# Cross-attention over 6,272 context rows on one core: TensorE and GpSimd loops written out, and queries projected two heads ahead

## The edit

- TensorE's loop over blocks 1 to 5, and GpSimd's, become straight code.
- In block 0 the queries of head h+2 are projected in slot h, not those of head h+1; both first heads are projected ahead of the first slot. Loads of the wq stages, ScalarE's high parts, VectorE's rotation products and GpSimd's sums and low parts are put in the matching order, and the weight split for slot h+2 on ScalarE goes to the head of slot h.
- SyncE asks for block 1's context in one run after slot 5; the loads of w1, w2, the sparse mask and wo in the last block are asked for at other slots, and wo's first piece becomes two.
- In the last unit of a block VectorE makes the masked minimum of the first score half ahead of the context splits of tiles 4, 5 and 6.
- VectorE's clearing of its running state moves to the start.

Hunks that only rename tiles or shift counters are left out.

```diff
@@ -380,38 +381,33 @@
             for h in range(HKV):
+                if h + 3 < HKV:
+                    for r in range(3):
+                        load_stage(3 * (h + 3) + r)
                 if h == HKV - 2:
-                    load_ctx(1, 6)
-                    sp.wait_ge(w_hi_ready, HKV)
-                    sp.wait_ge(w_lo_ready, HKV)
-                    for t in range(2):
-                        load_ctx(1, t)
+                    load_rope(1)
                 if h == HKV - 1:
...
                     turn_probs(h, i)
-                if h + 3 < HKV:
-                    load_stage(3 * (h + 3))
-                if 1 <= h < HKV - 2:
-                    for r in range(2):
-                        load_stage(3 * (h + 2) + 1 + r)
-                if h == HKV - 2:
-                    load_rope(1)
+                if h == HKV - 3:
+                    sp.wait_ge(w_hi_ready, HKV)
+                    sp.wait_ge(w_lo_ready, HKV)
                     sp.wait_ge(q_projected, 2 * HKV)
-                    for t in range(2, 6):
+                    for t in range(KT):
                         load_ctx(1, t)
...
                 for h in range(HKV):
+                    if h == HKV - 2:
+                        load_rope(b + 1)
                     if h == HKV - 1:
...
                         load_ctx(b + 1, t)
-                    if h == HKV - 2:
-                        load_rope(b + 1)
@@ -424,21 +420,24 @@
             sp.wait_ge(ctx_lo_ready, KT * NB)
-            load_wo(0)
-            for h in range(HKV * (NB - 1), HKV * NB):
-                if h == HKV * NB - 2:
+            for h in range(HKV):
+                for i in range(2):
+                    turn_probs(HKV * (NB - 1) + h, i)
+                if h < 2:
+                    load_wo(h)
+                elif h == 2:
+                    sp.wait_ge(k_projected, 16 * NB - 8)
+                    sp.dma_start(w1_sb, A["w1"].rearrange("(c p) n -> p c n", p=P)).then_inc(w12_loaded, 16)
+                elif h == 3:
+                    sp.dma_start(w2t_sb, A["w2t"].rearrange("(c p) n -> p c n", p=P)).then_inc(w12_loaded, 16)
+                elif h < 6:
+                    sp.wait_ge(v_projected, 16 * NB - 8)
+                    load_wo(h - 2)
+                elif h == 6:
                     sp.wait_ge(k_projected, 16 * NB)
-                    sp.dma_start(w1_sb[:, :, :], A["w1"].rearrange("(c p) n -> p c n", p=P)).then_inc(w12_loaded, 16)
-                    sp.dma_start(w2t_sb[:, :, :], A["w2t"].rearrange("(c p) n -> p c n", p=P)).then_inc(w12_loaded, 16)
-                    sp.dma_start(smask_sb[:, :, :], A["smask"].rearrange("(c p) n -> p c n", p=P)
-                                 ).then_inc(smask_loaded, 16)
-                    sp.wait_ge(v_projected, 16 * NB - 4)
-                    load_wo(1)
-                    load_wo(2)
-                for i in range(2):
-                    turn_probs(h, i)
+                    sp.dma_start(smask_sb, A["smask"].rearrange("(c p) n -> p c n", p=P)).then_inc(smask_loaded, 16)
             sp.wait_ge(v_projected, 16 * NB)
-            for i in range(3, WO_PARTS):
+            for i in range(4, WO_PARTS):
                 load_wo(i)
@@ -556,14 +555,14 @@
                 need(pe, acc_scaled, h - 1)
-                if isinstance(b, int) and b == 0:
-                    pe.wait_ge(q_products, h + 1)
+                if b == 0:
+                    pe.wait_ge(q_products, min(h + 2, HKV))
                 pe_spread(pe, h - 1, psn, pg, fac)
...
             fill(0)
-            if isinstance(b, int) and b == 0 and h < HKV - 1:
+            if b == 0 and h + 2 < HKV:
                 need(pe, acc_scaled, h)
-                pe_project_q(pe, h + 1)
+                pe_project_q(pe, h + 2)
             pe_scores(pe, b, g, s, 1)
@@ -599,12 +598,12 @@
-            for i in range(2):
+            for i in range(3):
                 pe_project_k(pe, 0, 0, i)
...
             pe_project_q(pe, 0)
-            for i in range(2, 4):
-                pe_project_k(pe, 0, 0, i)
+            pe_project_k(pe, 0, 0, 3)
+            pe_project_q(pe, 1)
@@ -612,7 +611,7 @@
             pe_block(0, first=True)
-            with pe.Fori(1, NB - 1) as b:
+            for b in range(1, NB - 1):
                 pe_block(b)
@@ -755,11 +754,11 @@
             w_hi(1)
-            for i in range(2):
+            for i in range(3):
                 act_k_hi(act, 0, 0, i)
             q_hi(0)
-            for i in range(2, 4):
-                act_k_hi(act, 0, 0, i)
+            act_k_hi(act, 0, 0, 3)
+            q_hi(1)
@@ -778,6 +777,8 @@
                 split_ctx(1, 6)
+                if start and h + 2 < HKV:
+                    w_hi(h + 2)
                 if prev:
@@ -788,12 +789,10 @@
                 act_plane(act, b, g, s, 1)
-                if start and h + 2 < HKV:
-                    w_hi(h + 2)
                 if s == 0:
-                    if start:
-                        q_hi(h + 1)
                     act_v_hi(act, b, g, 1)
+                    if start and h + 2 < HKV:
+                        q_hi(h + 2)
                     split_ctx(0, 0, 1)
@@ -802,9 +801,9 @@
                     keys(0)
-                    if start and h + 1 < HKV:
-                        q_hi(h + 1)
                     keys(1)
+                    if start and h + 2 < HKV:
+                        q_hi(h + 2)
                     act_pt(act, h, 0)
@@ -889,32 +888,35 @@
             rotate(0, 0, 1)
-            rotate_q(0)
             w_lo(1)
             rotate(0, 0, 2)
+            rotate_q(0)
             rotate(0, 0, 3)
-            for g in range(UNITS):
-                rotate_q(2 * g + 1)
-                nb, ng = (0, g + 1) if g < UNITS - 1 else (1, 0)
-                if g < UNITS - 1:
+            rotate_q(1)
+            def pool_unit(b, g):
+                first = b == 0 and g < UNITS - 1
+                nb, ng = (b, g + 1) if g < UNITS - 1 else (b + 1, 0)
+                if first:
                     w_lo(2 * g + 2)
-                rotate(nb, ng, 0)
-                if g < UNITS - 1:
+                if (b, g) != (0, 0):
+                    rotate(b, g, 3)
+                if first:
                     rotate_q(2 * g + 2)
-                rotate(nb, ng, 1)
-                if g < UNITS - 1:
                     w_lo(2 * g + 3)
+                if nb == NB:
+                    return
+                for i in range(2):
+                    rotate(nb, ng, i)
+                if first:
+                    rotate_q(2 * g + 3)
                 rotate(nb, ng, 2)
-                rotate(nb, ng, 3)
-            with pool.Fori(1, NB - 1) as b:
+            for b in range(NB):
                 for g in range(UNITS):
-                    for i in range(4):
-                        rotate(b + 1 if g == UNITS - 1 else b, (g + 1) % UNITS, i)
-            for g in range(UNITS - 1):
-                for i in range(4):
-                    rotate(NB - 1, g + 1, i)
+                    pool_unit(b, g)
             for at in (DVE_VAR2, DVE_VAR3, DVE_MS):
@@ -1078,6 +1080,9 @@
+            step(nc.vector.memset(n_run[:, 1, :], 3.0e38), wait=False)
+            step(nc.vector.memset(l_run[:, :], 0.0), wait=False)
+            nc.vector.memset(acc[:, :, :].rearrange("p h n -> p (h n)"), 0.0).then_inc(acc_cleared, 1)
             dve.wait_ge(x_loaded, 16)
@@ -1091,13 +1096,11 @@
             k_rope(0, 0, 1)
+            k_rope(0, 0, 2)
             q_rope(0)
-            k_rope(0, 0, 2)
-            step(nc.vector.memset(n_run[:, 1, :], 3.0e38))
-            step(nc.vector.memset(l_run[:, :], 0.0), DVE_MIX)
-            nc.vector.memset(acc[:, :, :].rearrange("p h n -> p (h n)"), 0.0).then_inc(acc_cleared, 1)
+            k_rope(0, 0, 3)
+            q_rope(1)
             dve.wait_ge(acc_cleared, 1)
-            k_rope(0, 0, 3)
@@ -1125,8 +1128,8 @@
                     acc_scale(h - 1, ph)
-                split_ctx(1, 6)
                 mask_scores(b, g, s, 0)
+                split_ctx(1, 4, 5, 6)
                 if s == 0:
@@ -1139,8 +1142,8 @@
                 plane_low(b, g, s, 1)
-                if b == 0 and h + 1 < HKV:
-                    q_rope(h + 1)
+                if b == 0 and h + 2 < HKV:
+                    q_rope(h + 2)
                 keep_sums(h, g, s)
@@ -1150,7 +1153,6 @@
                     fill(3)
-                    split_ctx(0, 4, 5)
                 else:
```

More of the change, by code:

```diff
@@ L143, in perceiver @@
         stage = [place(f"stage{i}", [P, DC, SC], F32, a) for i, a in enumerate(STAGE_AT)]
[L145 to L148, removed]
+        wk_f = [place("wk_f_hi", [P, DC, HKV * DH], F32, R_WK_HI), place("wk_f_lo", [P, DC, HKV * DH], F32, R_WK_LO)]
+        w1_sb, w2t_sb = (w[:, :, 0:D] for w in wk_f)
+        smask_sb, mixw = (w[:, :, D:2 * D] for w in wk_f)
         wo_v = [place("wo_v_hi", [P, DC, 2, D], F32, R_WV_HI), place("wo_v_lo", [P, DC, 2, D], F32, R_WV_LO)]
```

(9 more changed lines are left out.)

## The program it belongs to

```python
# layer 1: cross-attention
q = (layernorm(x) @ wq), 32 heads of 128;  k, v = (ctx @ wk), (ctx @ wv), 8 heads of 128
q = rope(q, 0..63);  k = rope(k, 0..6271)
attn = softmax(q @ k.T / sqrt(128) + mask, axis=-1)
x = x + (attn @ v) @ wo
# layer 2: masked linear product
x = x + gelu(layernorm(x) @ ((w1 @ w2.T) * sparse_mask) + b2)
# layer 3: four streams of 128, mixed by a 4 x 4 matrix from 50 Sinkhorn iterations
x = x + stream_mix(layernorm(x), W_res, W_pre, W_post, gate, W_branch)
```

## The kernel as it stood

| | before |
|---|---|
| median of 3 runs | 1118.73 us |
| the profiled execution's own time | 1120.43 us |
| its span | 1118.6 us |
| mean granted TensorE clock | 0.932 |
| TensorE (PE) busy | 972.7 us, 87% |
| TensorE weight load (PEld) busy | 901.6 us, 81% |
| VectorE (DVE) busy | 740.8 us, 66% |
| ScalarE (ACT) busy | 599.3 us, 54% |
| GpSimd (POOL) busy | 324.4 us, 29% |

### One profiled run, no edit

The page is one execution under the profiler, slowest core; times in us unless marked ns, Lnnn a source line. Parts: engine busy times, 40 slices in busy tenths (PEclk is TensorE's granted clock), DMA queues, the critical chain, the costliest instruction groups (busy, mean ns, idle before and its releaser), DMA issues. The chain is left out here.

```text
span 1118.6 us, 17294 instructions
## 1 busy us (share of the span) xinstructions
PE 972.7 (87%) x6152; PEld 901.6 (81%) x6152; DVE 740.8 (66%) x1449; ACT 599.3 (54%) x971; POOL 324.4 (29%) x268
## 2 busy tenths in 40 slices
PE   5989897999998999799998999989999999899100
PEld 5888887899987999699997999879998999756100
DVE  5554554877784777667776777847777777531787
ACT  3544434766675667557675666746666666530100
POOL 3341423333322333222333333223332322200200
PEclk9988989899999999999998999989999999999655
DMA  9243435344343432434343443434335432860000
GB/s 288 63 106 87 107 99 153 74 91 94 67 106 64 104 76 50 101 70 92 71 99 56 101 94 67 96 73 84 81 63 143 92 61 55 238 198 1 0 0 5
DMA packets 253193, 99.86 MB, mean 89 GB/s; under 512 B 206832, under 2 KB 244592, under 8 KB 253104
## 3 DMA queue, kind: packets, MB, share of 16 engines
q1 hardware_dynamic: 253104, 98.64, 38.7%
HBM read 47.11 MB, written 0.13 MB: 42 GB/s over the span
## 5 line engine op out<-in xcount | busy, mean ns | idle before, releaser
L876 POOL TENSOR_TENSOR rc<-rc,rs 128x448 f32<-128x448 f32 x112 | 130.7, 1167 | 427.6 <-DVE rs L1024 427.3
L454 PE MATMUL p_kv<-wv_hi,ct_hi 128*128 128x256 f32 x784 | 226.3, 289 | 2.8 <-POOL wv_lo L859 2.8
L455 PE MATMUL p_kv<-wv_lo,ct_hi 128*128 128x256 f32 x784 | 225.7, 288 | 0.0
L456 PE MATMUL p_kv<-wv_hi,ct_lo 128*128 128x256 f32 x784 | 225.1, 287 | 0.0
L881 POOL TENSOR_TENSOR kt_lo<-rc,kt_hi 128x448 fp32r<-128x448 f32 x112 | 152.6, 1362 | 173.8 <-ACT kt_hi L708 173.8
L1039 DVE SCALAR_TENSOR_TENSOR planes<-scores,planes 128x896 f16<-128x896 f32 x112 | 125.6, 1121 | 83.5 <-ACT planes L734 82.7
L454 PE MATMUL p_kv<-ct_hi,wk_hi 128*128 128x448 f32 x448 | 167.8, 375 | 12.0 <-DVE ct_lo L993 10.6
L1055 DVE CUSTOM_DVE_ANT_0 scores<-p_s,mask_sb,n_run 128x896 f32<-128x896 f32 x112 | 128.6, 1148 | 69.5 <-PE p_s L456 66.5
L455 PE MATMUL p_kv<-ct_lo,wk_hi 128*128 128x448 f32 x448 | 166.1, 371 | 0.0
L456 PE MATMUL p_kv<-ct_hi,wk_lo 128*128 128x448 f32 x448 | 165.9, 370 | 0.0
L454 PEld LDWEIGHTS p_kv<-wv_hi,ct_hi 128*128 128x128 f32 x784 | 154.6, 197 | 4.6 <-issue 4.1
(11 more groups left out here) (142 smaller groups left out, 1797.2 us busy)
## 6 DMA issues: line engine op xcount, KB each, us to landing
ctx_raw<-in_ctxT SPq DMA_DIRECT2D x49, 256.0 KB, 4.2
stage<-in_wq SPq DMA_DIRECT2D x16, 512.0 KB, 5.7
cos_sb<-in_cosT SPq DMA_DIRECT2D x7, 448.0 KB, 4.5
sin_sb<-in_sinT SPq DMA_DIRECT2D x7, 448.0 KB, 4.6
mask_sb<-in_mask SPq DMA_DIRECT2D x14, 224.0 KB, 3.7
wo_ct<-in_wo SPq DMA_DIRECT2D x1, 2304.0 KB, 15.0
stage<-in_wk SPq DMA_DIRECT2D x4, 512.0 KB, 3.8
stage<-in_wv SPq DMA_DIRECT2D x4, 512.0 KB, 3.6
```

What stands on the lines that cost most here:

```text
L454: nc.tensor.matmul(out, w_hi, x_hi, start=start, stop=False)
L455: nc.tensor.matmul(out, w_hi, x_lo, start=False, stop=False)
L456: return nc.tensor.matmul(out, w_lo, x_hi, start=False, stop=stop)
L876: nc.gpsimd.tensor_tensor(rc[:, i % 2, 0:HB], rc[:, i % 2, 0:HB], rs[:, i % 2, 0:HB], ALU.add).then_inc(k_rotated, 1)
```

## Expected

TensorE was taken to bound the kernel from about 26 to 1030 us, ahead of VectorE's unchanged 88 us tail. Savings of 17 + 11 + 5 + 10 + 5 = 48 us took 1118.7 to 1071 us, range 1050 to 1096.

## On the chip

New time over old: 0.9346, so faster.

The changed kernel takes 1044.82 us (median of 4 runs, 1042.06 to 1047.42), the kernel before 1117.54 us in the same comparison: ratio 0.9346, 95% interval 0.9312 to 0.9379. That is faster by 6.5%, about 73 us. The forecast was 1071 us with a range from 1050 us, so the direction was right and the gain was larger than the range allowed.

What follows compares the result with a forecast made beforehand.

Steps and rivals of the forecast that it cites:

- What bounds the kernel: Whole kernel: TensorE bounds it from about 26 us to 1030 us; the 88 us tail after belongs to VectorE, left alone.
- The loop written out: Blocks 1 to 5: 18.2 us of TensorE "issue" waits, in pairs at loop turns, should go, saving about 17 us.
- The rival: Blocks 1 to 5: fetching straight code stalls TensorE 4.5 us in each of 20 head pairs, about 1160 us; slower: chance 0.04.
- The masked minimum ahead of the context splits: About 2.2 us per block, 14.2 us in all: TensorE's wait for the minimum nearly all goes, saving about 11 us.
- The context loads of block 1: Block 1's context loads start earlier, so the second 5.4 us wait for ct_lo goes, saving about 5 us.
- Block 0's other waits: Block 0, 26 to 176 us: projecting queries two heads ahead with earlier stages takes about 10 us of TensorE's 16.2 idle.
- The clock: Block 0: a steadier granted clock, 0.89 there against 0.98 later, gives some 5 us.

## Afterwards

### Why the prediction was wrong in size, and right in direction

The forecast was 1071 us, 48 us faster, with a range from 1050 us; the kernel took 1044.8 us, 73 us faster. **The main cause of the measured outcome is that gaps in TensorE's work went, and with them the slow matmuls behind them:** many of the gaps had been paid twice, once as idle time and once as a stretch at half the clock. Between the profiles 45.2 us of TensorE's idle time went and 30.0 us of its busy time, with the same 6152 matmuls. The clearest single proof: in the kernel before, SyncE's two wq loads of a slot were moved ahead of the other weight load and of the second transpose, and nothing else. That took 5.8 us of idle time and 16.0 us of busy time out of block 0, and the whole kernel went from 1116.2 to 1094.2 us. Of the 16.0 us some 10 stood right behind the two long waits that went; the other 6 stood behind gaps that stayed, and why those no longer brought the clock down is open.

- **What bounds the kernel: right.** The forecast put all of it on TensorE ahead of the tail. TensorE is idle for 1.1 us in each block of 123.1 us now. The tail of layers 2 and 3 is unchanged: 88 us, with TensorE at about 9 us busy in both.
- **The loop written out, forecast 17 us: right in kind, the size met by two errors.** With TensorE's loop alone put back the changed kernel took 1065.2 us, 20.4 us more. In blocks 1 to 5 that was 13.7 us idle and 8.9 us at a lower clock. The forecast counted only idle time, took it as 17 us, which was too much, and left the clock out, which was too little; that 17 and 20.4 lie so near is luck in part. At a turn the two spread transposes wait 1.2 and 3.0 us for nothing that the profile shows, and score matmuls behind them take 0.57 us in place of 0.36. The Trainium skill ("Runtime: NRT & Kernel Launch", section on instruction fetch mechanics) says that a taken branch out of the pages at hand has to wait for its target's instructions, while straight code is fetched ahead. The trace agrees in what can be seen: the pairs of gaps stand at the turns, and the five blocks as straight code show no wait for "issue" at all.
- **The rival, that straight code would stall at 4.5 us per pair of heads and end at 1160 us: did not happen.** Reads of instructions even fell, from 59 packets in the kernel before to 49.
- **The masked minimum ahead of the context splits, forecast 11 us: too large.** With the splits put back ahead of it the kernel took 1049.2 us, 4.4 us more, hardly more than the scatter. The forecast took a wait of 2.2 us in a block as 2.2 us of the block. The wait did go, 12.3 us in all, but TensorE then waits 0.42 us for the splits that were moved back and 0.55 us for the low part of the keys, and its matmuls are busy 0.5 us longer per block. A block is shorter by 0.5 us, not by 2.2; two stretches at half the clock make most of the rest. With the loops of TensorE and GpSimd in place as well the kernel took 1075.7 us, 10.5 us more than with TensorE's loop alone put back, so beside the loop the move may have been worth nearly what was forecast; no run separates it there from GpSimd's loop.
- **The context loads of block 1, forecast 5 us: right from the trace.** The wait of 5.4 us at the end of block 0 is gone, and stood at 5.0 us in both runs that kept the old load order. No run changed these loads alone.
- **Block 0's other waits, forecast 10 us of idle time: close.** All idle time of block 0 fell by 18.9 us, 5.4 of them the context wait, which leaves 13.5.
- **The clock, forecast "some 5 us", all of it in block 0, and nothing for blocks 1 to 5: the step that failed.** The busy time fell by 30.0 us. The idle terms of the sum, 17 + 11 + 5 + 10 = 43 us, met 45.2 us, so the miss of 26 us is nearly all the clock. The forecast had the rows for it: the granted clock was 0.89 over block 0 and 0.98 over blocks 1 to 5. One less the clock, times the stretch, is 0.11 x 183 = 20 us and 0.02 x 650 = 13 us, and nearly all of it came back (17.5 and 10.4 us of busy time). It read the clock as something that one change improves a little, not as the second half of what many of the gaps cost. The Trainium skill ("TensorE: Matmul & The Clock Gate", Part 1: the HAM clock gate) has two states, 1.2 and 2.4 GHz. The trace agrees: behind the wait of 2.57 us in the kernel before, the ten microseconds of work have a granted clock of 0.51 and the next ten 1.00.

**Which part gave how much.** The query part with its loads, alone on the kernel before, gave 44.6 us (1120.2 to 1075.7 us). The loops and the minimum alone gave 30.9 us (1120.2 to 1089.3 us). Of the query part, 22 us are to be had by the order of two loads alone; in the kernel before, the wq loads stood in SyncE's queue behind a weight load that waited for GpSimd's split. With two heads ahead, delaying all three stage loads by some 10 us left the kernel at 1044.9 us, so the slack does the same work in another way. How the other 22 us divide between the context loads (5.4 us of wait and the clock behind it) and the waits for GpSimd's low parts in block 0 (9.4 us of waits before, 0.6 us after) was not separated by a run.

### What to carry to other kernels

Where TensorE is the bound and its granted clock is below 1 while it works, price a gap at its own length and the half-clock stretch behind it: one less the granted clock, times the stretch, is an upper estimate of what closing the gaps can give back, here 33 us by the rows, of which 28 came back in those stretches. Look in the queue of the engine that issues the loads for a load that waits for nothing itself but stands behind one that does; moving two such loads was worth 22 us on the kernel before. And take a wait off an engine's list only after asking what the same reordering makes late: a wait of 2.2 us per block was worth 0.5 us in straight code at full clock.

### What the runs showed of the hardware that was not expected

- A gap of 2.57 us was followed by 10 us at a granted clock of 0.51, in which TensorE was busy for 9.85 us. Behind that gap and one of 2.39 us the slow stretches cost 4.9 and 5.1 us, twice the gap each.
- Gaps of the same size do not always bring the clock down. With the splits ahead of the minimum, six waits of 2.2 us were followed by a fall two times. In block 0 a pair of gaps of 1.9 and 0.9 us, for the low keys and the low weights, stood three times in two kernels. Slow matmuls stood behind all three in the kernel before and behind none in the one with the wq loads moved. Around the first pair the clock was 0.66 over ten microseconds in the one and 1.00 in the other. A gap of 1.8 us in the changed kernel was followed by 32 matmuls of 5.97 us in place of 3.68. Windows of the kernel before and then of the other:

```profile
67.00:77.00 10.00, 8.54 (x43) 8.12 (x44) 4.03 (x6) 5.77 (x10) 7.16 (x6) 0.66 0.50 160
```

```profile
66.00:76.00 10.00, 8.29 (x64) 7.88 (x65) 4.03 (x6) 5.99 (x10) 7.15 (x6) 1.00 0.17 55
```

  43 matmuls were done in the one and 64 in the other, in nearly the same busy time.
- A turn of TensorE's loop, 810 matmuls long, shows about 4 us of gaps (15.7 us in four turns) and cost the kernel, with the clock behind them, about 5.6 us (22.6 us for the four).
